# The end of the last expert layer: wide sums for the last units, and the correction added from PSUM by VectorE

**Trace summary.** How to read it: one execution, slowest core, us unless ns; L and a number is a source line. 1 busy time by engine, 2 the same in 40 slices (tenths; PEclk the granted TensorE clock), 3 DMA queues, 4 the chain that set the end, 5 groups by cost and what they waited for, 6 DMA issues and landing times.

```text
span 304.0 us, 5899 instructions
## 1 busy us (share of the span) xinstructions
PE 294.0 (97%) x2285; PEld 273.4 (90%) x2285; DVE 237.4 (78%) x495; ACT 151.5 (50%) x305; POOL 124.0 (41%) x138
## 2 busy tenths in 40 slices
PE   7999999999999999999999999999999999999995
PEld 7979988877899999998888789888999999999994
DVE  2688966686969697898864568778989898796775
ACT  5639922435333343430871241487776555665561
POOL 5053494734500653402259421300539538370212
PEclk9999999999999999999999999999999999999998
DMA  7998536103007253004043500007796886935002
GB/s 248 415 361 318 192 123 236 49 0 106 0 2 267 97 176 111 2 0 138 7 142 113 174 3 2 1 0 232 234 317 186 285 254 200 320 77 175 0 2 60
DMA packets 12267, 42.76 MB, mean 141 GB/s; under 512 B 1392, under 2 KB 2112, under 8 KB 11600
## 3 DMA queue, kind: packets, MB, share of 16 engines
q1 hardware_dynamic: 8608, 27.37, 26.5%
q0 software_dynamic: 3536, 14.95, 14.9%
q10 hardware_dynamic: 96, 0.06, 0.1%
HBM read 41.89 MB, written 0.49 MB: 139 GB/s over the span
## 4 chain that ended last, share of the span: by engine, by line
PE 79%; DVE 11%; ACT 3%; issue 2%; POOL 2%; DMA 1%; SPq 0%; DVEq 0%; ACTq 0%; POOLq 0%
PE ps L617 76%; DVE hid_lo L1254 2%; PE ps L750 2%; DMA w_raw<-in_w_embed 1%; DVE hn L1296 1%; DVE stats L1266 1%; PE ps L781 1%; DVE hn L1254 1%; POOL rstd L473 1%; DVE hid L1254 1%; ACT gate_bc L1052 1%; DVE hn L1632 1%; DVE prod L1695 1%; POOL factor L467 1%; ACT lin L1170 0%
## 5 line engine op out<-in xcount | busy, mean ns | idle before, releaser
L496 POOL TENSOR_TENSOR f<-f_raw,f 128x386 fp32r<-128x386 f32 (+2 forms) x76 | 78.4, 1061 | 79.2 <-DMA f<-in_ffn 47.4
L617 PE MATMUL ps<-x_hi,f 128*128 128x296 f32 x288 | 64.2, 304 | 0.2 <-ACT act L1200 0.2
L617 PE MATMUL ps<-x_rest,f 128*128 128x296 f32 x288 | 62.5, 298 | 0.0
L617 PE MATMUL ps<-f,hid_hi 128*128 128x384 f32 (+1 forms) x270 | 55.5, 325 | 0.8 <-DVE hid_lo L1254 0.5
L1254 DVE TENSOR_TENSOR hid_lo<-hid,hid_hi 128x592 fp32r<-128x592 f32 (+1 forms) x49 | 43.7, 894 | 9.9 <-ACT hid_hi L1052 9.0
L617 PEld LDWEIGHTS ps<-x_rest,f 128*128 128x128 f32 x288 | 46.7, 188 | 0.0
L617 PEld LDWEIGHTS ps<-x_hi,f 128*128 128x128 f32 x288 | 45.9, 189 | 0.7 <-ACT act L1200 0.4
L1147 ACT ACTIVATE hid<-ps,cl 128x296 f32<-128x296 f32 x48 | 24.3, 508 | 39.5 <-PE ps L617 32.7
L617 PEld LDWEIGHTS ps<-f,hid_hi 128*128 128x128 f32 x270 | 42.4, 181 | 1.3 <-DVE hid_lo L1254 0.7
L617 PE MATMUL ps<-x_lo,f 128*128 128x296 f32 x144 | 43.0, 299 | 0.0
L617 PE MATMUL ps<-f,hid_lo 128*128 128x192 f32 (+1 forms) x240 | 39.0, 264 | 0.2 <-DVE hid_lo L1254 0.2
(11 more groups left out here) (172 smaller groups left out, 515.2 us busy)
## 6 DMA issues: line engine op xcount, KB each, us to landing
f_raw<-in_ffn SPq DMA_DIRECT2D x8, 769.0 KB, 4.3
f<-in_ffn POOLq DMA_DIRECT2D x8, 769.0 KB, 4.9
f_raw<-in_ffn SPq DMA_DIRECT2D x4, 1344.0 KB, 6.1
f<-in_ffn POOLq DMA_DIRECT2D x4, 1344.0 KB, 7.6
gate_bc<-values_by_rows SPq DMA_DIRECT2D x14, 296.0 KB, 5.2
f_raw<-in_ffn SPq DMA_DIRECT2D x8, 288.0 KB, 6.5
f<-in_ffn POOLq DMA_DIRECT2D x8, 288.0 KB, 4.8
gate_bc<-values_by_rows SPq DMA_DIRECT2D x14, 148.0 KB, 6.0
```

The costliest lines, as they stand in the source:

```text
L496: last = pool.tensor_tensor(lo[:, at:to], raw[:, at:to], hi[:, at:to].bitcast(F32), ALU.subtract)
L617: return pe.matmul(o, lhs, rhs, start=start, stop=stop, skip_group_check=True)
```

**Old kernel.**

| what | value |
|---|---|
| median of three runs | 305.49 us (305.38 to 305.62) |
| profiled execution, its own time | 305.8 us |
| its span | 304.0 us |
| TensorE busy | 294.0 us, 97% |
| VectorE busy | 237.4 us, 78% |
| ScalarE busy | 151.5 us, 50% |
| GpSimd busy | 124.0 us, 41% |

**Reference program.**

```python
h = jnp.einsum('th,ehf->tef', t, w1) + b1
h = _swiglu(h)
y = jnp.einsum('tei,eih->teh', h, w2) + b2
out = jnp.einsum('teh,te->th', y, full_w) * K
return x + out.astype(x.dtype).reshape(Bx, Sx, Hx)
```

**Patch.** Unit 21 goes through the same function as all before it, and the hi sums of units 22 and 23 take 384 columns too. ScalarE's three copies of the correction and GpSimd's three adds are gone. In their place VectorE, after the last rests, adds the second 192 columns to the residual straight from PSUM, tiles 0 and 1, tiles 2 and 3, then tile 4, each once TensorE has signalled the pair's last hi sums. TensorE waits for each of these adds before the lo sums of the same tiles, which write to the same banks.

```diff
-            pool.wait_ge(y_ready, TILES)
-            for k in range(3):
-                pool.wait_ge(gt_rows, 2 + k + 1)
-                pool.tensor_tensor(rows_pair(h, k), rows_pair(h, k), rows_pair(corr, k), ALU.add).then_inc(y_ready, 1)
...
             pe.wait_ge(down1_lo, PAIRS)
-            pe.wait_ge(hid1_lo_ready, UNITS * (PAIRS - 1) + 1)
+            down1_unit(UNITS * (PAIRS - 1))
             w = pair_weights(PAIRS - 1)
-            for t in range(TILES):
-                if t % 2 == 0:
-                    pe.wait_ge(gt_rows, 2 + t // 2 + 1)
-                for stat, part in ((hid1_hi, 0), (hid1_hi, 1), (hid1_lo, 0)):
-                    last = mm(two_sums(t)[:, 0:EMBED], stat[:, UNITS, t * P:t * P + rows_of(t)],
-                              w[:, part, UP1_N:UP1_N + EMBED], False, False)
-            last.then_inc(down1_done, 1)
...
-                    for part in range(2):
-                        mm(two_sums(t)[:, 0:EMBED], hi[:, t * P:t * P + rows_of(t)], w[:, part, at:at + EMBED], False, False)
+                    last = mm(two_sums(t), hi[:, t * P:t * P + rows_of(t)], w[:, :, at:at + EMBED], False, False)
+                    if u == UNITS - 1 and (t % 2 or t == TILES - 1):
+                        last.then_inc(rest_sums_done, 1)
             pe.wait_ge(hid1_lo_ready, UNITS * PAIRS - 1)
             for t in range(TILES):
                 if t in (0, 2):
                     pe.wait_ge(last_lo, t // 2 + 1)
+                if t % 2 == 0:
+                    pe.wait_ge(y_ready, TILES + t // 2 + 1)
...
-            for k in range(3):
-                if k < 2:
-                    act.wait_ge(sums_done, SUMS0 + k + 1)
-                else:
-                    act.wait_ge(down1_done, UNITS * (PAIRS - 1))
-                copy(rows_pair(corr, k), sums_of(k, 1)).then_inc(gt_rows, 1)
             hidden_hi(UNITS * PAIRS - 2)
...
             for k in range(3):
+                dve.wait_ge(rest_sums_done, k + 1)
+                dve.wait_ge(y_ready, TILES)
+                tt(rows_pair(h, k), sums_of(k, 1), rows_pair(h, k), add).then_inc(y_ready, 1)
+            for k in range(3):
                 dve.wait_ge(y_ready, TILES + k + 1)
```

More of the change, by code:

```diff
@@ L226, in vit_tower @@
         (a1_raw,) = placed(r_att_raw, ("a1_raw", [P, ATT1_N], F32))
-        (corr,) = placed(r_att_raw, ("corr", [P, TILES, EMBED], F32))
         (a0,) = placed(r_att_w, ("a0", [P, 2, ATT0_N], F32R))
@@ L357, in vit_tower @@
         spread2_ready, factor_ready, sums_done = sem("spread2_ready"), sem("factor_ready"), sem("sums_done")
+        rest_sums_done = sem("rest_sums_done")
         turned, x_hi_ready, x_lo_ready = sem("turned"), sem("x_hi_ready"), sem("x_lo_ready")
@@ L989, in down1_unit @@
                               False, False)
-                    if unit == UNITS * (PAIRS - 1) - 1 and t % 2:
-                        last.then_inc(sums_done, 1)
                 last.then_inc(down1_done, 1)
@@ L1757, in _ @@
             for k in range(3):
+                dve.wait_ge(rest_sums_done, k + 1)
+                dve.wait_ge(y_ready, TILES)
+                tt(rows_pair(h, k), sums_of(k, 1), rows_pair(h, k), add).then_inc(y_ready, 1)
+            for k in range(3):
                 dve.wait_ge(y_ready, TILES + k + 1)
                 if k < 2:
-                    dve.wait_ge(sums_done, SUMS0 + 2 + k + 1)
+                    dve.wait_ge(sums_done, SUMS0 + k + 1)
                 else:
```

**Estimate beforehand.** VectorE was taken to set the time at the kernel's end: 1.6 plus 0.2 us saved, 1.28 us of adds put on the path, final adds about 0.85 us earlier, hence 304.65 us, range 304.2 to 305.15.

**After the run.** Run time stayed within half a per cent, down by 0.35%.

The changed kernel takes 304.55 us (median of 22 runs) against 305.65 us for the kernel before beside it: ratio 0.9965, 95% interval 0.9955 to 0.9974. Its profiled span is 302.7 us instead of 304.0.

What follows compares the result with a forecast made beforehand.

Steps and rivals of the forecast that it cites:

- the forecast direction: Whole kernel: faster by over 0.2%, chance 0.73; within 0.2%, 0.22; slower by over 0.2%, 0.05.
- That GpSimd's adds made VectorE's half products slow: Last unit's product with the gates, in two halves: without GpSimd's adds 2.48 us falls to some 0.9, saving 1.6.
- the feared case: Kernel end: halves slow without GpSimd too, rests end at 299.5, new adds cost in full, 306.2 us; slower outcome 0.05.
- What the rests gain: VectorE's last three rests: the first falls from 1.0 to about 0.78 us, saving 0.2; they end near 297.7, not 299.53.
- That the new adds stand on the path with 1.28 us: After VectorE's rests: three adds from PSUM take 1.28 us on the path, from 297.75 to 299.05.
- is not later than VectorE: TensorE's sums before the final narrow ones: they end near 297.7 us, the first pair of tiles earlier.
- That GpSimd's absence is the gain and half of it is given back: Kernel end: final adds start near 299.2 instead of 300.06, gaining about 0.85 us, half of what GpSimd's absence frees.

**Why the prediction was right, and where a step missed.**

In what follows, VectorE's rests are what rounding leaves over of the last hidden features; TensorE's hi sums are its products with the rounded features, and its lo sums, the last of all, those with the rests.

The main cause: the kernel before ended on two chains of almost equal length, VectorE's rests (held up by GpSimd) and TensorE's hi sums (held up by ScalarE's copies and by narrow products), and the change shortened both. With GpSimd's adds moved to VectorE and everything else as before, the kernel gained 0.44 us (305.52 against 305.96 us; by the interval of the ratio 0.1 to 0.7 us); the whole change gained 1.10 (304.55 against 305.65 us; 0.8 to 1.4). The table gives the time from the start of VectorE's last unit of products to the first of the final adds, in the profiled executions.

| kernel | us |
|---|---|
| before | 5.61 |
| before, GpSimd's adds moved to VectorE, nothing else | 5.12 |
| changed, ScalarE's copies and TensorE's wait for them put back | 4.98, again 4.97 |
| changed | 4.41, again 4.42 |
| changed, the three new adds left out | 3.95 |
| changed, GpSimd busy with adds that nobody needs | 6.45 |

The point forecast, 304.65 us, lies 0.10 us from the median, and the forecast direction held. That it lies so near is in part luck: it stood 0.84 us below the 305.49 us measured first for the kernel before, while the gain was 1.10 us, from the 305.65 us which that kernel took beside the change.

- **That GpSimd's adds made VectorE's half products slow: right.** A half took 1278 ns beside them and 458 ns in the changed kernel. With GpSimd's adds moved to VectorE and ScalarE's copies and the narrow products kept, a half took 459 ns. With the changed kernel and GpSimd adding unrelated data at that moment, it took 1270 ns again and the kernel 306.69 us. So the feared case, halves that are slow for another reason than GpSimd, is out; its price, the kernel slower by about 0.7 us, is what the unrelated adds made of it (306.69 against 305.96 us).
- **What the rests gain: mis-sized.** The forecast put 1.8 us: 1.6 from the two halves and 0.2 from the first rest. The halves gave 1.65 us: from the first half to the first rest it is 0.75 us now and was 2.40. The rests gave 0.40 us (1.92 to 1.52), twice the forecast. The first one was put at 1.0 us before, but its own row has 1162 ns, as the last of GpSimd's adds held it too; now it takes 766. Together that is 2.05 us, 0.25 more than forecast.
- **That the new adds stand on the path with 1.28 us: right as an order of work, wrong as a price.** From the first of them to the first of the final adds the trace has 1.46 us (297.31 to 298.77), and the forecast had 1.45. But leaving them out brought only 0.46 us in the trace (4.41 to 3.95), and about 0.5 us in time by estimate, as TensorE's lo sums then start right behind its hi sums: the rest of the adds is hidden behind TensorE. In the changed kernel TensorE waits 0.23 us for the first of them, and the other two run beside its lo sums.
- **That GpSimd's absence is the gain and half of it is given back: wrong as an account of the causes.** The forecast noted only that TensorE "is not later than VectorE" after the change, and gave TensorE's shorter chain no part of the gain. Yet moving GpSimd's adds alone gave 0.49 of the 1.20 us in the trace, and VectorE then idled 0.74 us for TensorE. The wide sums and the adds from PSUM together gave 0.14 us more, and dropping the copies and the wait for them the last 0.57 us (4.98 to 4.41; 305.11 to 304.58 us on one chip). These shares hold for this order of steps, since neither chain gives its full part before the other is short enough: with GpSimd busy, the whole new order lost 0.84 us (5.61 to 6.45). No run separates the wide sums from the adds. With the copies in both kernels, the wide sums let TensorE's hi sums end 0.58 us sooner after that start (3.99 instead of 4.57 us), and the adds, which now stand before the lo sums, seem to use up most of that.

The sum still came out near, because it followed VectorE's chain, and that chain ends last both before and after the change, by little: TensorE waits 0.20 us for it before and 0.23 after.

**What to carry to other kernels.**

Before pricing what is taken off the chain that ends last, find when the second chain reaches the same join: here TensorE had waited only 0.2 us there, so relieving VectorE of GpSimd alone brought 0.44 us, and the whole change 1.10. An engine that is off the path can still lengthen the path by working at the same moment: when a VectorE operation with two inputs in SBUF takes longer than the same shape elsewhere (1278 against 458 ns here), look at what GpSimd does beside it. And an operation added to the path costs only what it moves the join, here 0.46 us for adds of 1.28 us.

**What the runs showed of the hardware.**

VectorE's operations on two SBUF tensors did not merely slow down beside GpSimd's adds: the two engines took turns. In the kernel before, GpSimd's first add ran from 295.04 for 1.13 us, to 296.17; VectorE's first half, started at 295.21 by the record, ended at 296.49, 0.32 us behind it. The second add ended at 297.36 and the second half at 297.69, 0.33 us behind. The third add ended at 298.14 and the first rest, twice as wide as a half, at 298.77, 0.63 behind. With the changed kernel and GpSimd adding unrelated data the three lags are the same, 0.33, 0.32 and 0.63 us. The timeline in short windows, VectorE's rows and GpSimd's:

```profile
294.83 0.46 DVE L1695 SCALAR_TENSOR_TENSOR prod<-act,lin 128x296 f32<-128x296 f32 x1
295.21 1.28 DVE L1254 TENSOR_TENSOR hid<-prod,gate_bc 128x296 f32<-128x296 f32 x1
...
296.41 1.28 DVE L1254 TENSOR_TENSOR hid<-prod,gate_bc 128x296 f32<-128x296 f32 x1
297.61 1.16 DVE L1254 TENSOR_TENSOR hid_lo<-hid,hid_hi 128x592 fp32r<-128x592 f32 x1
```

```profile
295.04 1.13 POOL L611 TENSOR_TENSOR hn<-hn,corr 128x384 f32<-128x384 f32 x1 [11.20 <-ACT corr L1052]
...
296.12 1.24 POOL L611 TENSOR_TENSOR hn<-hn,corr 128x384 f32<-128x384 f32 x1
...
297.32 0.82 POOL L611 TENSOR_TENSOR hn<-hn,corr 80x192 f32<-80x192 f32 x1
```

A half took 458 ns without GpSimd, so each half seems to have done most of its work after the add under way had ended. GpSimd seems to have waited likewise: its first two adds ended 0.88 and 0.87 us behind the VectorE operation ahead of them (295.29 and 296.49). That operation ahead of the first add, VectorE's product of activation and linear part, had started before it, at 294.83, and took its usual 0.46 us. The Trainium skill, page "SBUF — State Buffer", section "Who interferes with whom", says that a VectorE instruction with two SBUF inputs contends with a GpSimd instruction that reads SBUF. By the Trainium skill, same page, section "Summary: rules for kernel authors", the second of the two to issue is then blocked until the first has finished. The trace agrees: 1.28 us for an operation that takes 0.46 alone, ending a third of a microsecond behind the add that started before it.

By the section "Who interferes with whom" of that page of the Trainium skill, an instruction with at most one SBUF input, outside the 2-port modes, is free of this. The trace of the kernel before agrees: from 34.91 to 48.64 us GpSimd works on pairs of SBUF tensors without a break, and eight of VectorE's operations on one PSUM and one SBUF tensor fall into that time. They take no longer than the others of this shape; all sixteen lie between 541 and 560 ns.

```profile
34.91 13.73 POOL L496 TENSOR_TENSOR f<-f_raw,f 128x384 fp32r<-128x384 f32 x14 [9.50 <-DVE qz_a L1254]
35.21 1.94 DVE L1254 TENSOR_TENSOR vb<-ps,ce 111x384 f32<-111x384 f32 x4
```
